# Order of a spill and a weight load on SyncE's DMA queue in a two-layer conditioned residual kernel

### What is the reference?

```python
h = x + einsum('bij,bjk->bik', T[steps - 1], x)          # per batch, 256 x 256
def gated_ffn(h, wi0, wi1, wo):                          # 256 -> 1024 -> 256
    return (gelu(h @ wi0) * (h @ wi1)) @ wo
share  = gated_ffn(h, sWi0, sWi1, sWo)
expert = gated_ffn(h, Wi0[label], Wi1[label], Wo[label]) # label differs by batch
w = softmax(relu(concat(expert[:, 0], share[:, 0]) @ g0) @ g1)
out = h + expert * w0 + share * w1
```

### Which lines change?

SyncE's program only. The four spill DMAs of batch 4 (the fifth) and their way back are issued ahead of the load of the second half of the fourth expert's Wo, not behind it.

```diff
             load_x(4)
             swap_h_blocks(3)
             load_expert(3, WO[:1])
+            swap_h_blocks(4)
             load_expert(3, WO[1:])
-            swap_h_blocks(4)
             load_x(5)
             load_T(5)
             for a, b in PAIRS:
```

### What does the profiler show before the change?

How to read it: one execution, slowest core, us unless ns; L and a number is a source line. 1 busy time by engine, 2 the same in 40 slices (tenths; PEclk the granted TensorE clock), 3 DMA queues, 4 the chain that set the end, 5 groups by cost and what they waited for, 6 DMA issues and landing times.

```text
span 296.4 us, 5633 instructions
## 1 busy us (share of the span) xinstructions
PE 291.1 (98%) x2020; PEld 272.6 (92%) x2020; DVE 224.6 (76%) x435; ACT 175.6 (59%) x292; POOL 21.4 (7%) x38
## 2 busy tenths in 40 slices
PE   8999999999999999899999999999999999999995
PEld 7999989999899998788899998988899999899995
DVE  1889978896869787797548978898625879788445
ACT  3877627784576551985246775686314678486431
POOL 0002410000100003000000100200000010300010
PEclk9999999999999999999999999999999999999999
DMA  4997949682753535586212623966020443210001
GB/s 141 343 349 209 211 101 276 146 310 74 164 176 68 184 106 155 123 276 157 73 35 62 191 71 97 226 221 202 1 72 1 134 152 106 73 37 2 0 3 35
DMA packets 51760, 39.76 MB, mean 134 GB/s; under 512 B 19732, under 2 KB 43412, under 8 KB 51732
## 3 DMA queue, kind: packets, MB, share of 16 engines
q1 hardware_dynamic: 51060, 38.55, 44.3%
q0 software_dynamic: 256, 0.52, 1.2%
q10 hardware_dynamic: 416, 0.33, 0.4%
HBM read 35.19 MB, written 4.19 MB: 133 GB/s over the span
## 4 chain that ended last, share of the span: by engine, by line
PE 90%; DVE 3%; DMA 2%; issue 2%; ACT 1%; SPq 1%; DVEq 0%; POOL 0%; POOLq 0%; ACTq 0%
PE up_gate L1094 23%; PE up_lin L1094 23%; PE down L1128 9%; PE up_gate L1108 7%; PE up_lin L1108 6%; PE down L1130 5%; PE spare L1128 4%; PE front L1051 3%; PE front L1128 2%; PE spare L1130 2%; PE up_lin L1218 2%; PE front L1130 1%; DMA h_spill<-h_blocks 1%; DMA hT_blocks<-h_spill 1%; PE down L1125 1%
## 5 line engine op out<-in xcount | busy, mean ns | idle before, releaser
L1094 PE MATMUL up_gate<-hT_split,wi_split 128*128 128x256 f32 x576 | 77.3, 283 | 0.2 <-ACT hT_split L716 0.2
L1094 PE MATMUL up_lin<-hT_split,wi_split 128*128 128x256 f32 x576 | 76.9, 283 | 0.0
L1094 PEld LDWEIGHTS up_gate<-hT_split,wi_split 128*128 128x128 f32 x576 | 72.7, 192 | 0.6 <-issue 0.4
L1094 PEld LDWEIGHTS up_lin<-hT_split,wi_split 128*128 128x128 f32 x576 | 72.6, 192 | 0.0
L796 DVE TENSOR_TENSOR prod<-up_lin,prod 128x512 f32<-128x512 f32 x64 | 44.1, 689 | 33.2 <-PE up_lin L1094 23.4
L558 ACT ACTIVATE prod<-up_gate 128x512 f32<-128x512 f32 x64 | 38.2, 598 | 49.4 <-PE up_gate L1094 30.3
L801 DVE TENSOR_TENSOR prod_split<-prod,prod_split 128x512 fp32r<-128x512 f32 x64 | 43.7, 684 | 0.9
L562 ACT CAST prod_split<-prod 128x512 fp32r<-128x512 f32 x64 | 39.2, 613 | 8.3 <-DVE prod L796 8.3
L783 DVE TENSOR_TENSOR wi_split<-raw,wi_split 128x1024 fp32r<-128x1024 f32 x32 | 38.7, 1221 | 0.9 <-ACT wi_split L547 0.8
L1128 PE MATMUL down<-wo_split,prod_split 128*128 128x512 f32 x136 | 36.7, 395 | 0.0
L547 ACT CAST wi_split<-raw 128x1024 fp32r<-128x1024 f32 x32 | 33.2, 1050 | 0.0
(11 more groups left out here) (87 smaller groups left out, 289.0 us busy)
## 6 DMA issues: line engine op xcount, KB each, us to landing
raw<-in_L_cond_Wi_dram SPq DMA_DIRECT2D x32, 512.0 KB, 5.1
raw<-in_L_cond_Wo_dram SPq DMA_DIRECT2D x16, 512.0 KB, 3.8
raw<-in_L_cond_sWi_dram SPq DMA_DIRECT2D x8, 256.0 KB, 5.0
h_spill<-h_blocks SPq DMA_DIRECT2D x32, 64.0 KB, 1.9
out_dram<-out_sb SPq DMA_DIRECT2D x16, 128.0 KB, 2.3
x_sb<-in_x_dram SPq DMA_DIRECT2D x7, 256.0 KB, 3.0
T_blocks<-in_L_cond_T_dram SPq DMA_DIRECT2D x56, 32.0 KB, 2.4
hT_blocks<-h_spill SPq DMA_DIRECT2D x7, 256.0 KB, 2.8
```

Source lines behind the costliest of these rows:

```text
L1094: last = nc.tensor.matmul(bank[:, j, :], wi_split[m][:, net, l, c, f * P:(f + 1) * P], hT_split[:, b % 2, r, c, :], start=i == 0, stop=i = ...
```

### How long did it take before?

| | before |
|---|---|
| median of 3 runs | 298.83 us |
| profiled execution, its own time | 298.18 us |
| its span in the profile | 296.4 us |
| TensorE matmul busy | 291.1 us, 98% |
| VectorE busy | 224.6 us, 76% |
| ScalarE busy | 175.6 us, 59% |
| TensorE idle between 118 and 126 us | 1.02 us |
| TensorE's waits between 126 and 296 us | none listed |

### What happened to the run time?

New time over old: 0.9951, so close to no change.

The changed kernel takes 296.87 us (median of 13 runs, 296.29 to 299.21); the kernel before, in 13 runs, 298.66 us. The ratio over the single executions is 0.9951, 95% interval 0.9933 to 0.9969: faster by about 1.5 us (the two medians lie 1.79 us apart), and the interval lies clear of 1. The profiled executions took 296.65 us after and 298.18 us before, and their spans are 294.8 and 296.4 us. The granted clock is full in both. Over the 13 executions of the changed kernel it is 0.999 or 1.000, but for the slowest one, 299.21 us, which has a mean of 0.994.

A forecast was written before the change was run, and what follows sets the result against it. TensorE, busy for 98% of the span, was taken to bound the kernel. One term, 1.5 us off the first pair's opening, gave 298.8 - 1.5 = 297.3 us, between 296.6 and 298.2.

The forecast's parts named there:

- That this wait is the whole gain: Opening of the first pair: TensorE's only idle time in reach, 0.84 us for batch 4's transposed h plus 0.18 us.
- That both gaps go together: First pair's opening: the late cast causes the 0.84 us wait and, through table load and first gelu, the 0.18 us gap.
- That the spill starts 1.7 us earlier: SyncE's queue, batch 4: blocks turned at 109.21, spill issued at 110.93; the change lets it start 1.7 us earlier.
- The way to a slower time: First pair's opening: Wo load delays the way back some 3 us, TensorE waits about 1 us more; 299.8 us, chance 0.04.
- That the Wo half is early enough: SyncE's queue: the Wo half is issued some 3 us later, still about 10 us ahead of its use.
- The size of the term: First matmul to fourth tile: first pair 10.08 us, second 8.35 us; difference 1.7 us, of which 1.5 us is taken.
- That the listed gaps of 1.02 us are too small: First pair's opening: 1.7 us lost against 1.02 us of listed gaps, because matmuls after each gap also run longer.

### Why was the prediction right, and where its size came from?

The forecast was 297.3 us, between 296.6 and 298.2; measured were 296.87 us and a ratio of 0.9951.

**Main cause.** The kernel is faster because TensorE no longer waits for batch 4's transposed h at the opening of the first pair. The spill (the four DMAs that write its turned blocks to DRAM) starts 1.65 us earlier and runs without 512 KB of Wo in front of it, so the way back (the DMA that reads them back transposed) is issued 3.84 us earlier, and ScalarE's cast of what it brings starts 2.10 us earlier, at 117.03 us. From that pair's first matmul to its fourth tile TensorE took 9.92 us before and takes 8.35 us after, 1.57 us less, and the profiled spans differ by 1.6 us.

**That this wait is the whole gain: right.** With the Wo half and all later loads held until the way back had landed, about 2 us, so that x, T and the next Wi stood 0.4 to 0.6 us from where they stood before, the kernel took 296.61 us and kept the gain, so it does not come from them. With the spill put off to 113.83 us, where the cast came 2.25 us after the pair's first matmul and not 1.10 us ahead of it, the opening grew to 11.13 us and the profiled execution, at full granted clock like that of the changed kernel, was 2.56 us longer than it, 299.21 us.

**That both gaps go together: right, but by another path at its end.** The wait of 0.84 us for the operand and that of 0.18 us for the first product were both gone in every kernel whose cast started 1.1 us or more ahead of the pair's first matmul. Before, it started 1.04 us after it. The prediction gave the held-up table load and the first gelu as the reason for the second wait. The table load is on the path, the gelu is not: it ended at 123.89 us, and the product started at 124.40, when VectorE had done its closing work on batch 2, for which it had waited 0.75 us for a small copy that ScalarE makes behind the table load.

**That the spill starts 1.7 us earlier: right, and not the larger part.** It started 1.65 us earlier. Of the 3.84 us by which the way back was issued earlier, the rest, 2.19 us, is the quicker spill: from its first issue to the issue of the way back 3.13 us, in place of 5.32 us with 512 KB of Wo in front. The prediction put the cast near 117.4 us without counting on a shorter spill. It started at 117.03 us, because the shorter spill gave 2.19 us and the slower way back took 1.7 us of it away; that the two nearly cancel is luck. With the spill held until the Wo piece was split, which gave up 1.11 us of the earlier start, but with no Wo load in front, the kernel took 296.9 us, all of the gain; so the cleared way is nearly enough by itself. Whether the earlier start alone, with the Wo load still in front, would be enough was not tried.

**The way to a slower time, the Wo load holding up the way back by some 3 us: it did not come.** The way back took 4.6 us, against 2.9 us before. But the operand was whole at 118.38 us, 1.19 us ahead of the matmul that wants it. Even 3 us more than the 2.9 us would, as an estimate, have put the cast at 112.41 + 5.9 = 118.3 us, still ahead of the 119.13 us of the kernel before: the way to 299.8 us left out how much earlier the way back is issued. With the way back issued 0.57 us behind the Wo load the kernel took 296.76 us, the same. Nor is it shown that the Wo load is what slowed the way back: in the same trace a way back with a Wo load 1.13 us behind it took 2.8 us, and one with nothing behind it 4.8 us.

**That the Wo half is early enough: right.** It landed at 118.7 us (issue at 113.56 plus 5.1), and its cast starts at 129.13 us.

**The size of the term: overstated by 0.16 us, and then cut without a reason.** To price the wait, the prediction set the opening of the first pair, 10.08 us, against that of the second, which has no wait, 8.35 us, and so had 1.7 us. It took the start of the first pair, 118.09, from the timeline and the other three from the chain of waits, which dates the same matmul 0.16 us later (the fourth tile at 128.17 in the chain and at 128.01 in the timeline). In one view the difference is 9.92 - 8.35 = 1.57 us. The prediction then counted 1.5 us of its 1.7, for which no row gives a reason; that this came so near the measurement is luck.

**That the listed gaps of 1.02 us are too small: right, its reason only in part.** The prediction said that the matmuls behind a gap run longer. They do, by 0.09, 0.13 and 0.02 us. The larger part is 0.16 us at each of the two gaps: the third group starts 1.00 us late where 0.84 are listed, the seventh another 0.34 us where 0.18 are listed. In the trace a group of 0.88 us is followed by the next after 0.72 us when there is no wait, so 0.16 us of each group lies under the next one; the listed idle time starts at the end of the group and leaves that out. Together this is 1.58 us, 1.57 but for the rounding of the parts.

The Trainium skill says ("DMA: Bandwidth & Descriptors", section "Latency and other measured facts") that the latency of HBM, and with it the fixed part of a DMA, grows under load. The spill agrees in direction: its DMAs of 64 KB land in 1.8 us with free engines and in 3.2 us behind 512 KB. How much of that is latency and how much shared bandwidth, the runs here do not tell.

### What carries over to other kernels?

In a queue that issues in program order, put the short transfer that an engine waits for ahead of the long one that nothing needs for 10 us, and see that the long one's own wait doesn't stand in front of it. Once the operand is in time, look at what sets its time next before making the transfer earlier still: here the cast started between 1.1 and 3.1 us ahead of the pair's first matmul, but VectorE's own work kept the operand to 1.2 us ahead of the matmul that wants it, and the opening was 8.35 us each time. Size a gap by the distance between two matmuls of the same work with and without it, both from one view; here the idle time listed was 0.55 us short of it. And read the granted clock of every execution before a median is explained.

### What did the hardware show that was not expected?

Transfers of the same size and place in the queue took quite different times. A way back of 256 KB took 4.6, 3.5 and 3.0 us in three kernels in which the Wo load, x and T were issued at the same distances behind it (within 0.02 us), 2.6 us with nothing behind it until it landed, and about 4.4 us with the Wo load 0.57 us in front. Elsewhere in the changed kernel one took 2.8 us with a Wo load 1.13 us behind it and one 4.8 us with nothing behind it. Each is one transfer of one execution. The order of issue alone does not explain these times.

A load in front does slow what follows: the four spill DMAs of 64 KB took 1.8 us from issue to landing in the changed kernel and in the four variants, and 3.2 us in the kernel before, where they were issued 0.43 us behind the 512 KB of Wo.

A wait of TensorE cost more than the wait listed: 1.57 us for 1.02 us, and 2.78 us for 2.05 + 0.18 us where the spill was put off. That is 0.55 us over the listed time for two gaps in both cases, whatever their length, at full granted clock.

In the changed kernel ScalarE's change to the gelu table took 1.28 us, and the gelu began at once, at 121.20 for a load begun at 119.91 us. The Trainium skill ("ScalarE: Activation LUTs", section "What ACT_TABLE_LOAD costs") has about 1283 ns for the load, which this agrees with, and another 1380 ns of drain, which this trace doesn't show: the measurement decides, and the switch cost 1.29 us.
